# Layer 0 of a graph network: a window's sums in four strips of TensorE's array, totals stored harmonic by harmonic

**Profile.** One profiled execution on the slowest core, in us unless ns is written; L12 is line 12 of the kernel. 1 busy time (PEld: TensorE's weight loads), 2 busy tenths in 40 slices (PEclk: granted clock), 3 DMA queues, 4 the chain that ended last, 5 costly groups with the idle time before them and its releaser, 6 DMA issues. The chain is left out here.

```text
span 3917.1 us, 74755 instructions
## 1 busy us (share of the span) xinstructions
PE 3599.7 (92%) x17882; PEld 2345.2 (60%) x17883; DVE 2535.5 (65%) x4750; ACT 609.0 (16%) x1826; POOL 2865.7 (73%) x3029
## 2 busy tenths in 40 slices
PE   6999999999999998989977999999999999999997
PEld 4556565555555565555655666666666666666665
DVE  4666666666666666666647776766666767667665
ACT  2122122121221221221223000000000000000000
POOL 3777777777777777777746777777777777777775
PEclk8899999999988999998987999999999999999998
DMA  8555443433444343433424333333333333333333
GB/s 274 143 145 142 131 108 104 108 103 103 108 108 105 101 108 105 108 104 102 109 74 112 100 98 94 98 95 97 98 94 98 95 97 98 94 98 98 94 98 82
DMA packets 335518, 424.26 MB, mean 108 GB/s; under 512 B 68896, under 2 KB 255088, under 8 KB 335216
## 3 DMA queue, kind: packets, MB, share of 16 engines
q0 software_dynamic: 145376, 249.86, 26.6%
q1 hardware_dynamic: 169696, 139.72, 11.7%
q10 hardware_dynamic: 20400, 34.23, 2.6%
HBM read 338.58 MB, written 84.95 MB: 108 GB/s over the span
## 5 line engine op out<-in xcount | busy, mean ns | idle before, releaser
L543 POOL DMA_INDIRECT gathered<-src_table,edge_src x1563 | 1482.1, 948 | 505.7 <-issue 475.9
L543 POOL DMA_INDIRECT gathered<-x_table,edge_src x1451 | 1376.6, 949 | 499.4 <-issue 442.1
L657 PE MATMUL window<-product,spread 128*128 128x320 f32 x3150 | 1034.0, 486 | 6.0 <-DVE spread L948 6.0
L657 PEld LDWEIGHTS window<-product,spread 128*128 128x128 f32 x3150 | 652.7, 213 | 466.9 <-issue 275.9
L926 DVE TENSOR_TENSOR product<-w_banks,gathered 128x256 f32<-128x256 f32 (+1 forms) x896 | 341.7, 381 | 613.7 <-DMA gathered<-src_table,edge_src 606.6
L717 PE MATMUL fetch_bank_even<-row_parts,match 128*128 128x480 bf16 x2695 | 563.8, 366 | 0.3
L717 PE MATMUL fetch_bank_odd<-row_parts,match 128*128 128x480 bf16 x2695 | 563.7, 366 | 0.0
L639 PE MATMUL w_banks<-fc,hidden 64*128 64x192 f32 x3136 | 402.4, 354 | 160.5 <-DVE spread L948 155.2
L657 PE MATMUL window<-gathered,spread 128*128 128x160 f32 x2924 | 449.6, 305 | 78.7 <-DMA gathered<-x_table,edge_src 44.2
L657 PEld LDWEIGHTS window<-gathered,spread 128*128 128x128 f32 x2924 | 416.8, 192 | 141.8 <-issue 116.7
L931 DVE TENSOR_TENSOR product<-w_banks,gathered 128x192 f32<-128x192 f32 x1568 | 487.0, 345 | 0.0
(11 more groups left out here) (141 smaller groups left out, 2013.9 us busy)
## 6 DMA issues: line engine op xcount, KB each, us to landing
slab<-total SPq DMA_DIRECT2D x452, 80.0 KB
total<-slab SPq DMA_DIRECT2D x450, 80.0 KB
sums<-total SPq DMA_DIRECT2D x98, 320.0 KB
gathered<-src_table,edge_src POOLq DMA_INDIRECT x1563
gathered<-x_table,edge_src POOLq DMA_INDIRECT x1451
total<-zeros ACTq DMA_DIRECT2D x55, 320.0 KB
total<-zeros SPq DMA_DIRECT2D x45, 320.0 KB
radial<-in_radial ACTq DMA_DIRECT2D x224, 32.0 KB
```

Of the source, the lines that this page charges most:

```text
L543: pool.indirect_dma_start(place, None, table, bass.IndirectOffsetOnAxis(keep["src"][0:rows, t:t + 1], axis=0),).then_inc(rows_in[h], 16)
L657: mm = pe.matmul(window[:, 0:width], spread[:, h % 2, k, :], row, start=(k == 0), stop=row is rows[-1][1])
```

**Starting point.**

| what | value |
|---|---|
| median of the timed runs | 3917.56 us |
| profiled execution | 3918.95 us |
| its span in the profile | 3917.1 us |
| TensorE matmul busy | 3599.7 us, 92% |
| GpSimd busy | 2865.7 us, 73% |
| VectorE busy | 2535.5 us, 65% |
| ScalarE busy | 609.0 us, 16% |
| mean granted TensorE clock | 0.942 |

**Reference program.**

```python
h = silu(edge_scalars @ fcW1 / sqrt(8))
w = h @ fcW2 / sqrt(64)
wA, wB, wC, wD = w[:, :64], w[:, 64:128], w[:, 128:160], w[:, 160:192]
xs, xv = f_s[edge_src], f_v[edge_src]          # 64 scalars, 32 vectors
y0, y1 = edge_attr[:, :1], edge_attr[:, 1:4]
outA = wA * xs * y0
outD = wD * einsum('eud,ed->eu', xv, y1) / sqrt(3)
outB = wB[:, :, None] * xs[:, :, None] * y1[:, None, :]
outC = wC[:, :, None] * xv * y0[:, :, None]
agg = segment_sum(concat(outA, outD, outB, outC), edge_dst)
```

**Change tried.** In layer 0 each tile's matmul is made in four pieces, one per harmonic d: the stationary operand is the 32 columns of `spread` that belong to d, the moving operand the half of `product` that d needs, and the result goes to partitions 32d to 32d+31 of the window. VectorE then adds the window to `slab` in one instruction, without masks. In both layers the columns of `spread` and the rows of a window are ordered harmonic first, node second, and the totals in memory are four planes, one per harmonic; so a window is four blocks of 32 rows in memory, and a node's four rows in `sums` come from four planes. The tensor of masks and its load go.

```diff
+TILE_RUN = P * NY // P
+
+def planes(total):
+    return total.rearrange("(d n) f -> d n f", d=NY)
+
+def tile_runs(total, rows):
+    return planes(total)[:, rows, :].rearrange("d (g r) f -> d g (r f)", r=TILE_RUN)
...
-            sp.dma_start(slab[:], total[0:P, :]).then_inc(slab_stored, 16)
+            sp.dma_start(slab[:], planes(total)[:, 0:WIN, :]).then_inc(slab_stored, 16)
...
-                sp.dma_start(sums[:], total[0:NT * P * NY, :].rearrange("(t p d) f -> t p (d f)", p=P, d=NY)[
-                    bass.ds(tile, 1)].rearrange("t p f -> p (t f)")).then_inc(sums_in, 16)
+                sp.dma_start(sums[:].rearrange("p (d f) -> p d f", d=NY),
+                             planes(total)[:, bass.ds(tile * P, P), :].rearrange("d n f -> n d f")).then_inc(sums_in, 16)
...
-                    rows = total[bass.ds(base * NY, P), :]
+                    rows = planes(total)[:, bass.ds(base, WIN), :]
...
-                    mm = pe.matmul(window[:, 0:width], spread[:, h % 2, k, :], row,
-                                   start=(k == 0), stop=row is rows[-1][1])
+                    if not weighted:
+                        mm = pe.matmul(window[:, 0:D], spread[:, h % 2, k, :], row,
+                                       start=(k == 0), stop=row is rows[-1][1])
+                        continue
+                    for d in range(NY):
+                        slots, half = slice(d * WIN, (d + 1) * WIN), slice(0, D) if d == 0 else slice(D, PROD)
+                        mm = pe.matmul(window[slots, 0:D], spread[:, h % 2, k, slots], row[:, half],
+                                       start=(k == 0), stop=(k == CH - 1))
...
-                    spread[:, h % 2, :, :].rearrange("p k (n d) -> p k n d", d=NY),
-                    place.unsqueeze(3).broadcast_to([P, CH, WIN, NY]),
-                    keep["y"][:, bass.ds(c * CH, CH), :].unsqueeze(2).broadcast_to([P, CH, WIN, NY]),
+                    spread[:, h % 2, :, :].rearrange("p k (d n) -> p k d n", d=NY),
+                    place.unsqueeze(2).broadcast_to([P, CH, NY, WIN]),
+                    keep["y"][:, bass.ds(c * CH, CH), :].unsqueeze(3).broadcast_to([P, CH, NY, WIN]),
...
-                if not weighted:
-                    nc.vector.tensor_tensor(slab[:], window[:, 0:D], slab[:], ALU.add).then_inc(window_added, 1)
-                else:
-
-                    nc.vector.scalar_tensor_tensor(slab[:], window[:, 0:D], keep["harmonic_mask"][:, 0:1],
-                                                   slab[:], ALU.mult, ALU.add)
-                    dve.drain()
-                    nc.vector.scalar_tensor_tensor(slab[:], window[:, D:PROD], keep["harmonic_mask"][:, 1:2],
-                                                   slab[:], ALU.mult, ALU.add).then_inc(window_added, 1)
+                nc.vector.tensor_tensor(slab[:], window[:, 0:D], slab[:], ALU.add).then_inc(window_added, 1)
```

More of the change, by code:

```diff
@@ L157, in load_and_embed @@
                    ("window_nodes", keep["window_nodes"]), ("identity", keep["identity"]),
-                   ("harmonic_mask", keep["harmonic_mask"]), ("map0", keep["map0"]), ("map0_scale", map0_scale))
+                   ("map0", keep["map0"]), ("map0_scale", map0_scale))
         def front_bank(b):
@@ L176, in clear @@
             def clear(k):
-                rows = keep["total0"][k * (BATCH * PIECE):(k + 1) * (BATCH * PIECE), :]
-                sp.dma_start(rows.rearrange("(k p r) f -> p k (r f)", p=P, r=PIECE // P),
-                             keep["zeros"][:].unsqueeze(1).broadcast_to([P, BATCH, PIECE // P * D])
+                rows = planes(keep["total0"])[:, k * (BATCH * P):(k + 1) * (BATCH * P), :]
+                sp.dma_start(rows.rearrange("d (g k r) f -> d g k (r f)", k=BATCH, r=TILE_RUN),
+                             keep["zeros"][:].unsqueeze(1).broadcast_to([P, BATCH, TILE_RUN * D])
                              ).then_inc(keep["early_zeros"], 16)
@@ L360, in sum_over_edges @@
     total = keep["total0"] if weighted else keep["total1"]
-    width = PROD if weighted else D
     with ExitStack() as ctx:
@@ L567, in clear @@
             def clear(piece):
-                sp.dma_start(total[bass.ds((piece + EARLY * BATCH) * PIECE, PIECE), :].rearrange(
-                    "(p r) f -> p (r f)", p=P), keep["zeros"][:]).then_inc(late_zeros, 16)
+                sp.dma_start(tile_runs(total, bass.ds((piece + EARLY * BATCH) * P, P)),
+                             keep["zeros"][:]).then_inc(late_zeros, 16)
             def next_piece():
@@ L889, in loop_step @@
                     if h == 2:
-                        act.dma_start(keep["total1"][bass.ds(i * PIECE, PIECE), :].rearrange("(p r) f -> p (r f)", p=P),
+                        act.dma_start(tile_runs(keep["total1"], bass.ds(i * P, P)),
                                       keep["zeros"][:]).then_inc(next_zeros, 16)
@@ L1193, in build @@
             "identity": sb("identity", [P, P]),
-            "harmonic_mask": sb("harmonic_mask", [P, 2]),
             "zeros": sb("zeros", [P, PIECE // P * D]),
```

**Effect.** Change in run time: +5.0%.

The kernel became slower: 4113.87 us (median of 4 runs, 4109.93 to 4122.67) against 3917.39 us before (also 4 runs), a ratio of 1.0503 with a 95% interval from 1.0485 to 1.0521. The profiled execution's span is 4111.7 us, where it was 3917.1.

The account below looks back on a forecast made before the run. GpSimd's gathers were taken to bound layer 0 at 8.77 us a chunk, with TensorE's gain off the path; about 1 us more loading per layer against small savings at its end summed to about zero: 3917 us, range 3908 to 4200.

Parts of the forecast that it names:

- strips that overlap only in part: TensorE in layer 0: partial overlap of the 32-column matmuls, which the range of 3908 to 4200 us takes in.
- GpSimd's gathers set the pace: Layer 0: one tile takes GpSimd 1.25 us, a chunk of seven 8.77 us; TensorE has about 0.6 us to spare.
- The change leaves the gathers alone: Layer 0: gathers stay as they were; one VectorE addition a window, 383 ns, is removed off the path.
- the sum: Layer's end: 1 us more load against about half a microsecond in the last addition, perhaps one in last windows; about zero.
- overlap at least in pairs: TensorE, layer 0: 56 records a window take 4.3 us two at a time, so TensorE stays within 8.77 us.
- the estimate for four at a time: TensorE, layer 0: a window's 56 records would take 2.2 us if four strips ran at once.
- stayed off the path: TensorE, layer 0: what it gains from overlapping strips does not shorten the kernel, as the gathers take 8.77 us a chunk.
- The way to the slower side: Layer 0: strips run serially, 12.1 us a chunk on TensorE, about 745 us added, 4660 us; slower by over 0.2% had 0.35.
- The load of a tile's totals in smaller pieces: Layer's end: 640-byte pieces instead of 2560-byte ones; the 3.5 us load takes an estimated 1 us more, once per layer.

**Why the prediction was wrong.**

The forecast was no change, 3917 us, at 0.55; slower had 0.35. The measured time was 4113.87 us, 5.0% more (ratio 1.0485 to 1.0521). The range of 3908 to 4200 us took it in by luck: it was widened for strips that overlap only in part, and that did not happen.

**The main cause.** The new layout made the clears (zeros written into the totals ahead of the sums, by the sync queue for layer 0 and by ScalarE's for layer 1) and the slab transfers (a window's totals, loaded before the addition and stored after it) four-block transfers, which by their records ran on 4 DMA engines instead of 16. A clear of 320 KB went from 1.6 to 6.0 us, and in the first 45 windows a clear lies in the queue ahead of the slab's store. A store then held the next load back by 7.7 us (median from 200 to 600 us; 2.6 before), a window's cycle grew to 12.3 us, and GpSimd, which can feed a window every 8.77 us, had to wait. With nothing altered but the order in which the zeros are written, so that clears used sixteen engines again, the changed kernel took 3924.28 us, against 3912.11 for the kernel before on that chip. It takes both halves: in the kernel before, clears on four engines alone cost 75 us; slabs in planes, on four engines, tried with the full matmuls and fast clears, cost 11 us; both together cost 286 us with the full matmuls, and 196 us with the strips. What it is about the slabs stays open: in planes they run on fewer engines (1.47 us from first to last record, 0.56 before), and they also take longer to issue (0.55 to 0.70 us, 0.33 to 0.37 before). With each slab cut into four transfers on sixteen engines and the clears left on four, the kernel took 4202.85 us, but the queue then spent 1.75 to 3.40 us on issuing one slab, so this run doesn't separate the two.

By the Trainium skill (DMA: Bandwidth & Descriptors, section "Why a DMA increments its semaphore by 16 and not by 1"), a transfer uses the largest number of engines up to 16 that divides the slowest dimension of both its sides. The traces agree: with four planes slowest, 949 transfers of the sync queue left 4 records of 4 bytes each, where they had left 16. The same section of the Trainium skill says that a copy issued from the sync or the scalar queue uses the lowest-numbered engines. No record here names an engine, but clears on ScalarE's queue slowed the slabs of the sync queue (with the full matmuls put back, GpSimd made 307 gathers in 400 us when the sync queue's own clears were long done, and 320 once ScalarE's clears used sixteen engines as well), as transfers on the same few engines would.

Point by point:

- *GpSimd's gathers set the pace, 8.77 us a chunk of edges.* Right for the kernel before, and for the changed one from 1000 us on, with 320 gathers in 400 us in both.
- *The change leaves the gathers alone.* This is the step that failed. Gathers need free buffers, buffers need VectorE, VectorE needs the slab, and the slab's loop through memory, with the clears in it, was given no term in the sum, though the change rewrites these transfers. GpSimd made 145 gathers fewer in the first 1000 us, 182 us of its work. Before, 5.25 us went by between a load and its addition (median), where a load that VectorE waited for at the end of layer 0 took 1.92; with clears between, the new loop overran 8.77 us by 3.6 us a window (the mean from 200 to 600 us), an estimate of 160 us over 45 windows. Another 26 us came at the start: the first window began at 104.7 us instead of 78.5, since the first 3200 KB of zeros came late as well; it began at 100.9 in the kernel before with clears on four engines, and at 81.6 in the changed kernel with clears on sixteen. The store of the 45th window went out at 667.6 us instead of 466.5, 201 us late; about 12 us of this were made up by the end of layer 0.
- *Strips (the four matmuls of 32 columns each) overlap at least in pairs.* Right, and by more: a window's 56 records took 2.11 us where TensorE ran undisturbed, the estimate for four at a time being 2.2 us; the 14 records of the full matmuls took 4.04 us before. By the Trainium skill (TensorEngine Tiling (Array Packing), section "Theoretical Speedup") four tiles of 32 columns may give up to four times the speed. Since 28 matmuls of 160 columns are twice the columns of seven of 320, the estimate by that figure is half the time for a window. The trace agrees, with 2.11 us against 4.04. The time that was gained stayed off the path, as forecast: with clears on sixteen engines, kernels with and without strips came out alike, 12 and 11 us above the kernel before.
- *The way to the slower side: strips one after another, 4660 us.* It did not happen. Undoing the strips in the changed kernel gave 4197.69 us, worse than with them. Nearly all of the difference came after the 45th window: from 1000 to 1400 us that kernel made 307 gathers, where the one with strips made 320. TensorE can begin a window only once the addition of the last one is done (it waited 61 us for that in this stretch, and 46 us with the strips), so after a late slab the longer matmuls leave it less time to catch up. That this is the reason is argued and not shown.
- *The load of a tile's totals in smaller pieces takes about 1 us more at each layer's end.* It did not: until TensorE started it took 3.5 us at the end of layer 0 and 3.4 us at the end of layer 1, in both kernels. The ends of the layers grew all the same, which the sum had at about zero. From the last window of layer 0 to the first of layer 1 it took 63.4 us before and 69.5 after, and from the last window to the end of the span 18.2 and 21.1 us: 9 us in all. Part of this is the slab's: at the end of layer 0 its last load took 3.37 us until the addition, where it had taken 1.92, and from its store to the load of the totals it was 3.54 us, where it had been 2.03. With the clears on sixteen engines 8 of the 9 us are still there; with the 3 us at the start they are nearly all of the 12 us which that kernel lost.

**What to carry to other kernels.**

A new layout in memory changes more than the size of the pieces: look at the outermost dimension of every transfer that touches it, clears included, since four blocks outermost ran on a quarter of the engines here. Data whose order doesn't matter, such as zeros, can be written with a larger dimension outermost; here that alone brought the loss from 196 us down to 12.

For a loop that goes through memory, write down its cycle (load, add, store, and whatever lies in the queue between) beside the pace of the busiest engine, even if no wait shows it; its spare time is what the change may spend.

**What the runs showed that was not expected.**

- Two slow transfers cost far more together than the sum of both: 75 and 11 us alone, 286 us together, all with the full matmuls. Between 200 and 600 us a window's cycle was 10.2 us on average with the clears alone on four engines, 8.76 (the pace of the gathers) with the slabs alone, and 12.6 with both. What fits, though no run shows it by itself, is that a slab's slower transfers cost little as long as the loop has time to spare, and cost in full once the clears have used that up.
- The slab transfers and clears with an outer dimension of four blocks also took longer to issue, 0.55 to 0.70 us in the sync queue's rows where it had been 0.33 to 0.37. The clears with 32 groups outermost keep the 0.60 us, so that goes with the shape of the pattern, not with the number of engines.
- Four strips of TensorE, each fed its own 160 columns of f32, really ran at once: 0.038 us a record (2.11/56), against 0.154 us for a record of 161 columns over the whole array (ten in 1.54 us in the kernel before).
